# Third attention: moving the operand copies from VectorE to ScalarE and GpSimd's pieces to a later tile

## The edit

In the third attention's three batches with a following one, the copy of queries and keys out of PSUM and the cast of their first piece leave VectorE. ScalarE does both, reading PSUM twice, after the exponentials of tiles 9 and 13; the first piece is now cast from PSUM and not from the copy. GpSimd makes its two pieces after its tiles 10 and 14, where it made them after tiles 8 and 12, and now waits for ScalarE's copy through the semaphore that frees the PSUM bank. The first batch's operands, made before the attention begins, stay on VectorE.

```diff
--- before.py
+++ after.py
@@ -612,7 +612,7 @@
                              **{k: per[2] for k, per in others.items()})
             return first, loop, last
 
-        def small_phases(tag, work, products, last_own, norms, steps, last_steps=0, early_steps=0, by_tensor=0):
+        def small_phases(tag, work, products, last_own, norms, steps, last_steps=0, early_steps=0, by_tensor=0, leads=2):
             spills = 16 * (3 * PIECES - 1)
             end = [f"y{GROUPS - 1}", "yT", "out"]
             core = dict(scores=ST_TILES, probs=ST_TILES, causal=ST_TILES, pv=PV_CALLS, y=GROUPS, inverse=GROUPS)
@@ -626,7 +626,7 @@
                     return (old_names(n) if b > 0 else []) + (last_own(n) if b == B - 1 else [])
 
                 if b < B - 1:
-                    more = dict(step=steps - 6 + 3 * GROUPS + last_steps * (b > 0) + early_steps * (b < B - 2), **{f"stack{g}": 16 * STACK_READS for g in range(GROUPS)}, pieces=GROUPS, lead=2, piece=4)
+                    more = dict(step=steps - 6 + 3 * GROUPS + last_steps * (b > 0) + early_steps * (b < B - 2), **{f"stack{g}": 16 * STACK_READS for g in range(GROUPS)}, pieces=GROUPS, lead=leads, piece=4)
                     work = small_names(own, small_following(products), ["v"])
                 else:
                     more = dict(step=3 * (GROUPS - 1) + 2 * last_steps, pieces=GROUPS - 1, lead=0, piece=0, var=0, rstd=0, normed=0, split=0,
@@ -652,7 +652,7 @@
         M1 = M0.then(1, B2.work.then(1, LAST_ROUTING + expert_names() + ["hT", "q", "k"] + FIRST_STACKS + FIRST_MAXIMA + ["v"]),
                      var=1, rstd=1, normed=1, step=LAST_STEPS, spots=1, routed=2, inputs=EXPERTS, expert=EXPERTS,
                      evicted=EXPERTS)
-        C0, C1, C2 = small_phases("c", M1.work, PLAIN, before_ffn, 1, 9, 1, CHOICES, by_tensor=1)
+        C0, C1, C2 = small_phases("c", M1.work, PLAIN, before_ffn, 1, 9, 1, CHOICES, by_tensor=1, leads=0)
         F0 = Stage.first("f", C2.work, norms=B, normed=(B, 0), step=(3 * B, 0))
         F1 = F0.then(1, C2.work.then(1, ffn_names()))
 
@@ -869,7 +869,10 @@
 
             def other_pieces(s, w):
 
-                pool.wait_ge(s.lead.sem, s.lead.at(0, w + 1))
+                if w < s.lead.per:
+                    pool.wait_ge(s.lead.sem, s.lead.at(0, w + 1))
+                else:
+                    s.work.wait_copied(pool, 0, "qk"[w])
                 rest = sums[:, w, :]
                 nc.gpsimd.tensor_tensor(rest, qk, piece[:, w, 0, :], ALU.subtract).then_inc(s.piece.sem, 1)
                 pool.wait_ge(s.piece.sem, s.piece.at(0, 2 * w + 1))
@@ -951,7 +954,7 @@
                     if n == FFN_NORM_STEPS[k]:
                         inverse_root(F0, 0, k)
 
-            stage((C0, C1, C2), 1, F0, 0, NORM_STEP, norms_of_ffn)
+            stage((C0, C1, C2), 1, F0, 0, NORM_STEP, norms_of_ffn, lead=2)
             for k in range(FFN_EARLY, B):
                 inverse_root(F0, 0, k)
 
@@ -1645,6 +1648,17 @@
                 else:
                     copy(s, b, "hT", hT[:, :])
 
+            def operand(s, w):
+
+                name = "qk"[w]
+                if w == 0:
+                    act.wait_ge(s.spilt.sem, s.spilt.at(0, 0))
+                else:
+                    act.wait_ge(s.piece.sem, s.piece.at(0, 1))
+                s.work.wait_ready(act, 0, name)
+                nc.scalar.activation(piece[:, w, 0, :], bank(s, name)[:, :], ACT.Copy)
+                nc.scalar.activation(qk, bank(s, name)[:, :], ACT.Copy).then_inc(free(s, name), 1)
+
             def small(phases, rope, beside):
                 _, loop, last = phases
                 for k, s in enumerate(loop):
@@ -1653,6 +1667,9 @@
                             copy(s, 0, "old_yT", yN)
                         if n == SMALL_TURN_STEP:
                             small_hT(s, 0, rope)
+                        for w in range(2):
+                            if not rope and n == OPERAND_STEP + 4 * w + 1:
+                                operand(s, w)
 
                     small_attention_of(s, 0, more)
                     small_values(s, 0)
@@ -2346,21 +2363,16 @@
             homes(step, TILES, ROUTED).then_inc(M1.routed.sem, 1)
             experts(M1)
 
-            def plain(s, b, step, w, k, on_gpsimd):
+            def plain(s, b, step, w, k):
 
                 name = "qk"[w]
                 if k == 0:
                     pieces_out(s, b, w)
                     s.work.wait_ready(dve, b, name)
-                    if on_gpsimd:
-                        operand_taken(s, w)
                     v.tensor_copy(qk, bank(s, name)[:, :]).then_inc(free(s, name), 1)
                     s.work.wait_copied(dve, b, name)
-                    if on_gpsimd:
-                        leading_piece(s, w)
-                    else:
-                        first_piece(step, w)
-                elif not on_gpsimd:
+                    first_piece(step, w)
+                else:
                     other_pieces(s, b, step, w)
 
             combine_first(step)
@@ -2368,8 +2380,8 @@
             spread_from_stats(C0, 0, c_step)
             normalised(C0, 0, 0, X[:, 0:TILES, :], H).then_inc(C0.normed.sem, 1)
             for w in range(2):
-                plain(C0, 0, c_step, w, 0, False)
-                plain(C0, 0, c_step, w, 1, False)
+                plain(C0, 0, c_step, w, 0)
+                plain(C0, 0, c_step, w, 1)
             combine(step, 1)
             step.end()
             first_maxima(C0, c_step)
@@ -2386,10 +2398,6 @@
 
                 def following(n):
                     norm_at(s, 0, step, n, NORM_STEP, tiles_of(X, b + 1))
-                    for w in range(2):
-                        for k in range(2):
-                            if n == OPERAND_STEP + 4 * w + k:
-                                plain(s, 0, step, w, k, True)
 
                 attention(s, 0, step, GROUP, own, following)
                 step.end()
```

## The program it belongs to

```python
x = x + _L1_attn_ref(_layernorm(x, axis=-1), Wq, Wk, Wv, Wo, bo)

def _L1_attn_ref(x, Wq, Wk, Wv, Wo, bo):     # 16 heads of 8 channels
    q, k, v = (split_heads(x @ W) for W in (Wq, Wk, Wv))
    scores = jnp.einsum('bhqd,bhkd->bhqk', q, k) / jnp.sqrt(jnp.float32(8))
    scores = jnp.where(causal, scores, -jnp.inf)
    attn = jax.nn.softmax(scores, axis=-1)
    ctx = jnp.einsum('bhqk,bhkd->bqhd', attn, v).reshape(b, n, 128)
    return ctx @ Wo + bo
```

## Where the time went without the edit

| | |
|---|---|
| median time | 1137.45 us |
| profiled execution: time, span | 1132.56 us, 1130.8 us |
| PE busy over the span | 956.8 us (85%) |
| DVE busy | 861.3 us (76%) |
| ACT busy | 585.9 us (52%) |
| POOL busy | 565.7 us (50%) |

### Profiler output for the unedited kernel

The page is one execution under the profiler, slowest core; times in us unless marked ns, Lnnn a source line. Parts: engine busy times, 40 slices in busy tenths (PEclk is TensorE's granted clock), DMA queues, the critical chain, the costliest instruction groups (busy, mean ns, idle before and its releaser), DMA issues.

```text
span 1130.8 us, 20110 instructions
## 1 busy us (share of the span) xinstructions
PE 956.8 (85%) x6316; PEld 641.7 (57%) x6348; DVE 861.3 (76%) x2224; ACT 585.9 (52%) x1042; POOL 565.7 (50%) x958
## 2 busy tenths in 40 slices
PE   6899999999999989987888888762993778888888
PEld 3477777777677767765444545332881434444535
DVE  4879977998799968997798989843114799897953
ACT  3467745774677545762445445442540345555551
POOL 2188727873787467872434343214706644453330
PEclk9999999999999989998998988855995899999999
DMA  5000000000000000623303032003312531313101
GB/s 152 1 2 1 1 1 1 0 0 0 1 0 0 0 20 14 123 64 112 101 23 100 22 101 69 1 10 30 73 43 57 122 91 33 101 36 95 35 1 38
DMA packets 60048, 47.41 MB, mean 42 GB/s; under 512 B 14292, under 2 KB 56376, under 8 KB 59960
## 3 DMA queue, kind: packets, MB, share of 16 engines
q1 hardware_dynamic: 57272, 41.81, 13.9%
q0 software_dynamic: 2688, 4.54, 2.6%
HBM read 33.11 MB, written 12.58 MB: 40 GB/s over the span
## 4 chain that ended last, share of the span: by engine, by line
PE 54%; DVE 27%; issue 7%; POOL 4%; ACT 3%; DMA 3%; SPq 2%; another core or an unknown queue 0%; DVEq 0%; ACTq 0%; POOLq 0%
PE work L971 9%; PE scores L1009 8%; PE values L1031 8%; PE work L980 6%; DVE MX L1826 6%; PE values L1045 5%; PE work L1158 3%; PE scores L1005 3%; PE values L1381 3%; PE scores L1010 2%; DVE QS L1850 2%; DVE sums L1873 2%; DVE MX L1822 2%; DVE stats L1776 1%; DMA KS<-k_pieces 1%
## 5 line engine op out<-in xcount | busy, mean ns | idle before, releaser
L1561 ACT ACTIVATE PS<-scores 128x512 f32<-128x512 f32 x320 | 186.4, 599 | 184.0 <-PE scores L1005 181.9
L855 POOL TENSOR_SCALAR_AFFINE_SELECT PS<-PS 128x256 f32<-128x256 f32 (+1 forms) x320 | 117.5, 375 | 223.5 <-ACT PS L1561 221.7
L847 POOL TENSOR_TENSOR PL<-full,PH 128x512 fp32r<-128x512 f32 x160 | 205.8, 1286 | 29.3 <-POOL full L835 29.1
L1826 DVE TENSOR_REDUCE MX<-work 128x1 f32<-128x512 f32 (+2 forms) x384 | 176.9, 502 | 35.9 <-PE work L982 35.3
L980 PE MATMUL work<-KS,QS 72*128 72x512 bf16 (+3 forms) x512 | 140.9, 315 | 18.1 <-DMA KS<-k_pieces 8.9
L1536 ACT ACTIVATE full<-scores 128x512 f32<-128x512 f32 x160 | 95.4, 597 | 113.1 <-PE scores L1010 79.2
L1005 PE MATMUL scores<-QS,KS 108*128 108x384 bf16 (+3 forms) x512 | 130.0, 317 | 21.9 <-DVE QS L1850 11.3
L1818 DVE CUSTOM_DVE_ANT_0 work<-work,causal 128x128 f32<-128x128 f32 (+3 forms) x256 | 119.8, 500 | 27.0 <-PE work L980 25.2
L835 POOL TENSOR_SCALAR_AFFINE_SELECT PH<-PH 128x256 fp32r<-128x256 f32 (+1 forms) x160 | 60.1, 376 | 139.2 <-ACT PH L1537 138.9
L1873 DVE RECIPROCAL sums<-sums 128x128 f32<-128x128 f32 x128 | 120.5, 942 | 0.0
L1045 PE MATMUL values<-PS,VS 128*32 128x512 f32 (+3 forms) x1024 | 97.3, 483 | 8.6 <-POOL PS L855 8.5
(11 more groups left out here) (221 smaller groups left out, 2082.3 us busy)
## 6 DMA issues: line engine op xcount, KB each, us to landing
QS<-q_pieces SPq DMA_DIRECT2D x93, 96.0 KB
KS<-k_pieces SPq DMA_DIRECT2D x93, 96.0 KB
k_pieces<-piece SPq DMA_DIRECT2D x40, 128.0 KB, 2.4
q_pieces<-piece SPq DMA_DIRECT2D x24, 128.0 KB, 2.4
W<-in_w SPq DMA_DIRECT2D x1, 2048.0 KB, 8.1
exp_out<-sums SPq DMA_DIRECT2D x8, 256.0 KB, 2.3
rows_home<-yT SPq DMA_DIRECT2D x4, 256.0 KB, 2.3
out<-X SPq DMA_DIRECT2D x4, 256.0 KB, 2.3
```

What stands on the lines that cost most here:

```text
L847: nc.gpsimd.tensor_tensor(PL[:, n % P_RING, :], full[:, n % FULL_RING, :], PH[:, n % P_RING, :].bitcast(F32), ALU.subtract).then_inc(s.low ...
L855: nc.gpsimd.affine_select(blocks, blocks, [[0, blocks.shape[1]], [1, P]], ALU.is_ge, nought, base=0, channel_multiplier=-1).then_inc(s.cau ...
L1561: nc.scalar.activation(PS[:, n % PS_RING, :], st[n % ST_BANKS][:, :], ACT.Exp, scale=HD_S ** -0.5).then_inc(s.probs.sem, 1)
L1826: last = v.tensor_reduce(MX[:, g % 2, i, h % GROUP:h % GROUP + 1], src[:, c:c + w], AX_X, ALU.max, negate=True)
```

## Measured

Change in run time: +0.61%.

The changed kernel takes 1145.74 us (median of 20 runs) where the kernel before takes 1137.94 us (median of 20). The ratio is 1.0061, with a 95% interval of 1.004 to 1.0081: slower by some 6.9 us, which is also how far the means of the 20 runs lie apart. The prediction was 1139 us, at most 1144.5.

What follows compares the result with a forecast made beforehand. The prediction took the end of the key pieces, which TensorE's first maxima of the next batch need, to set the pace. Later keys cost 4.0 us, VectorE returns 2.4: +1.6 us, to 1139 us, at most 1144.5.

Steps and rivals of the forecast that it cites:

- the gate is the keys, and not VectorE: At TensorE's first maxima of the next batch: the key pieces' end sets the pace; two batches waited there, 2.9 us.
- the lost waits ahead of the gate bring nothing: Before TensorE's first use of the new keys: GpSimd's lost 2.00 us and TensorE's 1.20 us only lengthen the wait there.
- the gate moves by 4.0 us: At the end of GpSimd's key pieces: about 1.7 us later in the first and third batch, 0.6 in the second.
- VectorE gives 2.4 us back behind the gate: After TensorE's first use of the new keys: shorter waits for VectorE save about 1.2 us in each of two batches.
- its strongest way to the slower side: Behind the gate: VectorE gives nothing back and the longer stalls cost TensorE clock, for 1144 us.

## Afterwards

### Why the prediction was wrong

The prediction said that VectorE's saved copies would be swallowed ahead of one gate, TensorE's first use of the next batch's stacked keys (KS), that the gate would come later by 4.0 us in all, since GpSimd would finish its pieces of the keys later, that a relieved VectorE would give 2.4 us of it back behind the gate, and that the sum of +1.6 us would not matter. The measured ratio is 1.0061 (1.004 to 1.0081), some +6.9 us.

**The main cause.** ScalarE copies the keys out of PSUM one tile too late. After tile 13's exponential it takes out the values and makes its two key passes, 1.93 us from the first exponential's start to the next's in the third batch (1024.56 to 1026.49), before tile 14's exponential releases the mask ahead of GpSimd's key pieces. The key pieces end 1.5, 1.9 and 3.0 us later in the three batches, and TensorE waits 13.6 us for the keys where it waited 2.9. With ScalarE's copies moved one tile earlier, and nothing else, the kernel took 0.9984 of the time before (0.9962 to 1.0006). With ScalarE left late, but GpSimd's work on the key pieces cut from 3.1 to 1.0 us, it took 0.9971 (0.9947 to 0.9995).

**That the gate is the keys, and not VectorE: right, as far as the runs show.** Cutting the same pieces in the kernel before gave 0.9955 (0.9931 to 0.9979), so the gate was very likely there already. With the cut in both kernels the change is 0.0016 slower where it was 0.0061, and that is less than the intervals resolve. Freeing VectorE of the copies, with ScalarE and GpSimd both at the old tiles, gave 0.9985 (0.996 to 1.0009), no gain that can be measured.

**That the lost waits ahead of the gate bring nothing: right.** GpSimd's wait for VectorE of 2.00 us and TensorE's for the masks of 1.20 us in the third batch are gone. TensorE came to the gate 2.0, 3.1 and 0.2 us earlier in the three batches, counted from the batch's value product, and stood there longer, 5.95 us for 2.40 in the third.

**That the gate moves by 4.0 us: right in its cause, its size open.** Forecast were 1.7, 0.6 and 1.7 us; the pair of traces shows 1.24, 0.81 and 3.39, or 5.44. The third batch is the odd one: its query product was already 1.0 us late (13.34 us behind the value product against 12.31) after a stretch of low clock (0.71 and 0.72 in the 6 us from 1010.33 us), and one store took 1.4 us longer to issue. Without these two it would have moved by about 1.0 us and the three batches by about 3.0, an estimate from the figures just given. The prediction's reckoning named ScalarE's place and GpSimd's tile 14 together. Of the two it is ScalarE's that decides: with VectorE still copying and only GpSimd late, the ratio was 1.0004 (0.9978 to 1.003).

**That VectorE gives 2.4 us back behind the gate: this step failed.** The waits did shrink. Behind the gate TensorE waited for VectorE 1.5 us before and 0.6 after the change in the first batch, 1.9 and 0.9 in the second, 0.9 and 0.9 in the third, so some 1.9 of the 2.4 us were there. These are the waits of the first batch, from the gate to the next value product, before (925.81 to 942.54 us) and then after (933.80 to 952.21):

```profile
PE scores L1005 <- DVE QS L1850: 0.8, 1, 0.8
PE work L980 <- DVE yT L1896: 0.7, 2, 0.5
```

```profile
PE scores L1008 <- DVE QS L1867: 0.4, 1, 0.4
PE work L983 <- DVE yT L1913: 0.2, 1, 0.2
```

But the stretch from the gate to the next value product grew, by 1.68, 0.22 and 0.00 us: in place of 2.4 us given back, 1.90 us were added. What took it is TensorE's clock, most plainly in the first batch. Stretches of 3 us from the gate on in the first batch, before and then after the change (the column behind POOL's count is the granted clock):

```profile
925.81:928.81 3.00, 3.00 (x26) 1.51 (x27) 2.86 (x11) 1.32 (x4) 1.25 (x3) 1.00 0.50 125
928.81:931.81 3.00, 1.68 (x18) 1.10 (x18) 2.90 (x7) 1.59 (x3) 1.22 (x3) 1.00 0.05 10
```

```profile
933.80:936.80 3.00, 3.00 (x16) 1.89 (x20) 1.63 (x6) 0.60 (x1) 0.31 (x1) 0.50 0.52 144
936.80:939.80 3.00, 3.00 (x17) 1.07 (x10) 1.27 (x5) 0.60 (x1) 0.36 (x2) 0.50 0.01 3
```

Before, TensorE had stood idle for 0.45 us and ran at a granted clock of 1.00. After the change it had stood for 3.73 us and ran at 0.50 for 6 us, with 16 matmuls in the first 3 us where 26 had fit.

The prediction named this outcome as its strongest way to the slower side (nothing given back, the longer stalls costing clock, 1144 us) and put it at the edge of its range. The trace before gave a reason to weigh it more: the third batch's wait of 2.40 us had already been followed by a clock of 0.62 and 0.81, and the gate's move was to make the waits longer in all three batches. It also shows why the third batch's stretch behind the gate did not grow: its low clock was paid for before the change (after it 0.50 and 0.94 followed).

**What stays open.** How the 6.9 us divide between the later keys and the clock behind the stalls isn't settled, and one pair of traces cannot settle it, since low stretches of clock fall in other places from one trace to the next. With ScalarE one tile earlier the key pieces ended only 0.8, 0.8 and 1.8 us sooner than with the change, while the batches' times differ by 2.25, 2.09 and 2.10 us in that pair of traces. In that kernel the low clock fell ahead of the gate in the first two batches (0.50 in the 6 us from 915.45 us, 0.51 in the 3 us from 970.00 us), and not behind it: in the first, TensorE still waited 0.78 us for the keys, so what was lost ahead of the gate was absorbed there, and in the second it did not wait. The fourth batch's 1.40 us between the change and the kernel before come with such a low stretch, too (0.57 and 0.86 in the 6 us from 1065.82 us, where the kernel before had 1.00 at the same place of the batch), with no instruction of the change near it. With GpSimd at its old tiles and ScalarE late, the key pieces ended later still (24.23, 26.26, 26.07 us), yet the ratio was only 1.0028 (1.0007 to 1.0048). TensorE then waited 10.2 us for masks ahead of the gate, and at the gate 0.95 us in the first batch and 1.36 in the third, with a granted clock of 1.00 behind both. That would fit a cost of the long stall itself, but it is not shown: the interval overlaps the change's, and in the second batch, without any wait for the keys, the clock fell all the same (0.51 and 0.50 in the 6 us from 990.25 us).

### What to carry to other kernels

Before moving work to an idle engine, find the gate that the work feeds, and place the work by the time at which that gate's input is ready: here one tile of an engine that is busy half of the time was worth more than the whole change. Count all that stands between two releases of an engine, for the next release also feeds the engine behind it: with the change ScalarE took out the values and made two key passes between two exponentials, 1.93 us from start to start, and the second exponential released the mask ahead of GpSimd's key pieces. Where a change shortens the way to a gate and moves the gate later, the idle time gathers in one long stall, and TensorE's clock behind it is a term of the sum: in the first batch here it was 0.50 for 6 us behind a stall of 3.73 us, and the way from the gate to the next value product took 1.68 us longer, though the waits for VectorE on it were shorter.

### What the runs showed of the hardware

In the traces of all eight kernels TensorE waited for KS fifteen times in these batches. The waits of 0.45, 0.78, 0.83, 0.95 and 1.36 us were followed by a granted clock of 1.00 in the next 3 us, and those of 1.46 to 5.95 us by 0.50 to 0.62. In the first batch the next value product came 16.32 to 16.73 us behind the gate after a wait of the first kind, and 18.41 and 18.42 us after one of the second (3.73 and 2.34 us); in the third batch 15.89 us, twice, and 17.44 to 17.50 us (six waits, 1.46 to 5.95 us). So with the low stretch it came 1.5 to 2.1 us later, and no later after a long wait than after a short one of the second kind.

The length of the last wait alone does not foretell a low stretch. With the change one followed a wait of 1.65 us at 1010.33 us (0.71), where the same wait before the change had 1.00 behind it. With ScalarE late and GpSimd at its old tiles one began in the second batch 6 us behind the gate (0.51, 0.50 and 0.85 in the 9 us from 990.25 us on), where TensorE's waits around its start were of 0.41, 0.54 and 0.79 us.

GpSimd's subtraction took 1.15 to 1.20 us on 512 columns and 0.30 to 0.33 us on 64, over these batches in all eight traces: an eighth of the columns took about a quarter of the time.
